# Last attention of a four-layer model: exponentials summed tile by tile, placed between two maxima on VectorE

### What is the reference?

```python
def _L3_attn_ref(hidden_states, scaling, qkv_w, qkv_b, o_w, o_b):
    ...
    xq = xq * scale[None, None, None, :]
    xk = jnp.repeat(xk, rep, axis=2)
    xv = jnp.repeat(xv, rep, axis=2)
    scores = jnp.einsum('bqhd,bkhd->bhqk', xq, xk)
    probs = jax.nn.softmax(scores.astype(jnp.float32), axis=-1).astype(xq.dtype)
    out = jnp.einsum('bhqk,bkhd->bqhd', probs, xv)
    out = out.reshape(B, S, H * D)
    return out @ o_w.T + o_b
```

### Which lines change?

DVE's addition of a group's two tiles becomes two additions of one tile, one ahead of each of the group's two reductions of maxima. GpSimd's addition is split by tile as well, each part after DVE's of the same tile. An exponential waits for the sums of the tile that had its slot, where it waited for those of both tiles of the group. The join is split: DVE joins the first head's two accumulators, GpSimd the second head's, right after its last two sums of the job.

```diff
     def pe_sum(self, e, ji):
...
-        e.wait_ge(*self.joined(ji + 1))
+        e.wait_ge(*self.joined0(ji + 1))
+        e.wait_ge(*self.joined1(ji + 1))
...
     def act_exp(self, e, ji, kt):
         n = 16 * ji + kt
         if n >= 4:
             e.wait_ge(*self.pv(n - 3))
-            if kt % 2 == 0:
-                e.wait_ge(*self.acc0(n // 2 - 1))
-                e.wait_ge(*self.acc1(n // 2 - 1))
+            e.wait_ge(*self.acc0(n - 3))
+            e.wait_ge(*self.acc1(n - 3))
...
     def dve(self, e):
...
                 if g == self.SUM and ji:
                     self.dve_join(e, ji - 1)
-                self.dve_sum(e, *((ji, g - 1) if g else (ji - 1, 7)))
+                self.dve_sum(e, *((ji, 2 * g - 2) if g else (ji - 1, 14)))
                 if g == self.LOW and ji + 2 < 32:
                     self.dve_low(e, ji + 2)
                 (j0, u0), (j1, u1) = self.max_units(ji, g)
                 self.dve_max(e, j0, u0)
+                self.dve_sum(e, *((ji, 2 * g - 1) if g else (ji - 1, 15)))
                 if g == self.INVERT and ji:
                     self.dve_invert(e, ji - 1)
                 self.dve_max(e, j1, u1)
...
-    def dve_sum(self, e, ji, g):
+    def dve_sum(self, e, ji, kt):
...
-        ac, p, n = self.AC[ji % 2][:, :, 0, :], self.PTB[g % 2][:, :, 0, :], 8 * ji + g
+        ac, p, n = self.AC[ji % 2][:, kt % 2, 0, :], self.PTB[kt // 2 % 2][:, kt % 2, 0, :], 16 * ji + kt
...
-        e.wait_ge(*self.exp(2 * n + 2))
-        if g:
-            e.wait_ge(*self.acc0(n))
+        e.wait_ge(*self.exp(n + 1))
+        if kt >= 2:
+            e.wait_ge(*self.acc0(n - 1))
             e.tensor_tensor(ac, ac, p, ALU.add).then_inc(self.acc0.sem)
...
     def dve_join(self, e, ji):
...
-        e.wait_ge(*self.acc0(8 * ji + 8))
-        e.wait_ge(*self.acc1(8 * ji + 8))
-        e.tensor_tensor(ac[:, 0, :, :], ac[:, 0, :, :], ac[:, 1, :, :], ALU.add).then_inc(self.joined.sem)
+        e.wait_ge(*self.acc0(16 * ji + 16))
+        e.tensor_tensor(ac[:, 0, 0, :], ac[:, 0, 0, :], ac[:, 1, 0, :], ALU.add).then_inc(self.joined0.sem)
...
     def pool(self, e):
...
-                self.pool_sum(e, *((ji, g - 1) if g else (ji - 1, 7)))
+                self.pool_sum(e, *((ji, 2 * g - 2) if g else (ji - 1, 14)))
+                self.pool_sum(e, *((ji, 2 * g - 1) if g else (ji - 1, 15)))
+                if not g and ji:
+                    self.pool_join(e, ji - 1)
...
+    def pool_join(self, e, ji):
+
+        ac = self.AC[ji % 2]
+        e.wait_ge(*self.acc1(16 * ji + 16))
+        e.tensor_tensor(ac[:, 0, 1, :], ac[:, 0, 1, :], ac[:, 1, 1, :], ALU.add).then_inc(self.joined1.sem)
```

More of the change, by code:

```diff
@@ L2486, in __init__ @@
         self.pv = k.counter("l3_pv", 512)
-        self.acc0 = k.counter("l3_sums_vector", 256)
-        self.acc1 = k.counter("l3_sums_gpsimd", 256)
-        self.joined = k.counter("l3_sums_joined", 32)
+        self.acc0 = k.counter("l3_sums_vector", 512)
+        self.acc1 = k.counter("l3_sums_gpsimd", 512)
+        self.joined0 = k.counter("l3_sums_joined_vector", 32)
+        self.joined1 = k.counter("l3_sums_joined_gpsimd", 32)
         self.ou = k.counter("l3_outputs", 32)
@@ L2814, in dve @@
                     self.ln.dve_stats(e, ji // 8 - 1, ji % 8 - 1, 2)
-        self.dve_sum(e, 31, 7)
+        self.dve_sum(e, 31, 14)
+        self.dve_sum(e, 31, 15)
         self.dve_join(e, 31)
@@ L2852, in dve_top @@
         e.tensor_reduce(self.NM[ji % 2], self.PM[ji % 2], AX.X, ALU.max, negate=True).then_inc(self.top.sem)
-    def dve_sum(self, e, ji, g):
+    def dve_sum(self, e, ji, kt):
         if ji < 0:
             return
-        ac, p, n = self.AC[ji % 2][:, :, 0, :], self.PTB[g % 2][:, :, 0, :], 8 * ji + g
-        if not g and ji >= 2:
+        ac, p, n = self.AC[ji % 2][:, kt % 2, 0, :], self.PTB[kt // 2 % 2][:, kt % 2, 0, :], 16 * ji + kt
+        if not kt and ji >= 2:
             e.wait_ge(*self.den(ji - 1))
-        e.wait_ge(*self.exp(2 * n + 2))
-        if g:
-            e.wait_ge(*self.acc0(n))
+        e.wait_ge(*self.exp(n + 1))
+        if kt >= 2:
+            e.wait_ge(*self.acc0(n - 1))
             e.tensor_tensor(ac, ac, p, ALU.add).then_inc(self.acc0.sem)
@@ L2898, in pool, with pool_sum @@
             for g in range(self.GROUPS):
-                self.pool_sum(e, *((ji, g - 1) if g else (ji - 1, 7)))
+                self.pool_sum(e, *((ji, 2 * g - 2) if g else (ji - 1, 14)))
+                self.pool_sum(e, *((ji, 2 * g - 1) if g else (ji - 1, 15)))
+                if not g and ji:
+                    self.pool_join(e, ji - 1)
                 if g == self.MULTIPLY and ji:
                     self.pool_divide(e, ji - 1)
-        self.pool_sum(e, 31, 7)
+        self.pool_sum(e, 31, 14)
+        self.pool_sum(e, 31, 15)
+        self.pool_join(e, 31)
         self.pool_divide(e, 31)
-    def pool_sum(self, e, ji, g):
+    def pool_sum(self, e, ji, kt):
         if ji < 0:
             return
-        ac, p, n = self.AC[ji % 2][:, :, 1, :], self.PTB[g % 2][:, :, 1, :], 8 * ji + g
-        if not g and ji >= 2:
+        ac, p, n = self.AC[ji % 2][:, kt % 2, 1, :], self.PTB[kt // 2 % 2][:, kt % 2, 1, :], 16 * ji + kt
+        if not kt and ji >= 2:
             e.wait_ge(*self.den(ji - 1))
         e.wait_ge(*self.acc0(n + 1))
-        if g == self.LOW - 1 and ji + 2 < 32:
+        if kt == 2 * self.LOW - 2 and ji + 2 < 32:
             e.wait_ge(*self.qlow(ji + 3))
-        if g:
-            e.wait_ge(*self.acc1(n))
+        if kt >= 2:
+            e.wait_ge(*self.acc1(n - 1))
             e.tensor_tensor(ac, ac, p, ALU.add).then_inc(self.acc1.sem)
```

### Where does the old version spend its time?

The page is one execution under the profiler, slowest core; times in us unless marked ns, Lnnn a source line. Parts: engine busy times, 40 slices in busy tenths (PEclk is TensorE's granted clock), DMA queues, the critical chain, the costliest instruction groups (busy, mean ns, idle before and its releaser), DMA issues.

```text
span 2722.0 us, 40185 instructions
## 1 busy us (share of the span) xinstructions
PE 2437.7 (90%) x14958; PEld 1138.5 (42%) x14958; DVE 2028.1 (75%) x3139; ACT 1438.3 (53%) x2501; POOL 1052.0 (39%) x664
## 2 busy tenths in 40 slices
PE   6799985988868977896879999999999999999897
PEld 4444444453335654664423333333333333333344
DVE  7887776427879965996578888788878887788542
ACT  5576651627647753775335555455545554455462
POOL 1011110406845531554015555455545555455430
PEclk9899988999989999999899999999999999999999
DMA  5000000010000000000100000000000000000000
GB/s 210 0 1 1 1 1 14 41 42 1 31 16 1 2 32 1 1 1 17 43 1 9 9 5 9 9 9 9 9 5 9 9 9 9 9 9 5 9 1 16
DMA packets 21119, 42.12 MB, mean 15 GB/s; under 512 B 10494, under 2 KB 12670, under 8 KB 19644
## 3 DMA queue, kind: packets, MB, share of 16 engines
q1 hardware_dynamic: 20924, 39.55, 4.1%
HBM read 35.09 MB, written 4.45 MB: 15 GB/s over the span
## 4 chain that ended last, share of the span: by engine, by line
PE 62%; DVE 28%; issue 6%; ACT 3%; POOL 0%; DMA 0%; DVEq 0%; POOLq 0%; ACTq 0%; SPq 0%
PE PS L2642 13%; PE PS L2633 12%; PE PS L1239 6%; DVE NR L2846 5%; PE PS L2603 5%; DVE W L2864 2%; DVE WK L2191 2%; PE PS L673 2%; PE PS L674 2%; PE PS L672 2%; DVE NR L274 2%; PE PS L1221 2%; DVE WK L2167 2%; DVE WK L271 1%; DVE WK L2174 1%
## 5 line engine op out<-in xcount | busy, mean ns | idle before, releaser
L2846 DVE TENSOR_REDUCE NR<-PS 128x2 f32<-128x1024 f32 x512 | 626.1, 1223 | 208.6 <-PE PS L2604 208.5
L2742 ACT ACTIVATE WK<-PS 128x1024 f32<-128x1024 f32 x512 | 496.6, 1022 | 486.0 <-PE PS L2633 411.1
L2917 POOL TENSOR_TENSOR W<-W,WK 128x1024 f32<-128x1024 f32 x224 | 527.2, 2353 | 477.0 <-DVE W L2864 408.0
L2642 PE MATMUL PS<-WK,W 128*64 128x512 f32 x2048 | 494.1, 603 | 0.0
L2633 PE MATMUL PS<-WK 64*128 64x512 f16 (+1 forms) x4096 | 484.0, 376 | 0.0
L2864 DVE TENSOR_TENSOR W<-W,WK 128x1024 f32<-128x1024 f32 x224 | 283.8, 1267 | 14.7 <-ACT WK L2742 14.6
L2633 PEld LDWEIGHTS PS<-WK 64*128 64x128 f16 (+1 forms) x4096 | 198.9, 94 | 219.3 <-ACT WK L2742 6.5
L2642 PEld LDWEIGHTS PS<-WK,W 128*64 128x64 f32 x2048 | 124.1, 136 | 249.2 <-issue 173.3
L2603 PE MATMUL PS<-WK 64*128 64x512 f16 x512 | 196.2, 383 | 30.5 <-DVE NR L2846 28.9
L2604 PE MATMUL PS<-WK 64*128 64x512 f16 x512 | 196.2, 383 | 0.0
L2206 POOL TENSOR_TENSOR WK<-WK,W 128x512 f32<-128x512 f32 x64 | 113.3, 1792 | 176.1 <-DVE WK L2151 93.8
(11 more groups left out here) (368 smaller groups left out, 4269.9 us busy)
## 6 DMA issues: line engine op xcount, KB each, us to landing
XB<-l_rdens SPq DMA_DIRECT2D x62, 128.0 KB, 2.8
W<-in_mw SPq DMA_DIRECT2D x8, 512.0 KB, 12.2
W<-in_l2w SPq DMA_DIRECT2D x1, 3114.0 KB, 11.5
W<-in_f1w SPq DMA_DIRECT2D x1, 2816.0 KB, 18.8
W<-in_l3w SPq DMA_DIRECT2D x1, 2816.0 KB, 9.8
W<-in_f3w SPq DMA_DIRECT2D x1, 2816.0 KB, 10.3
W<-in_mw SPq DMA_DIRECT2D x8, 256.0 KB, 12.4
la_second_tables<-W SPq DMA_DIRECT2D x1, 2048.0 KB, 6.2
```

Source lines behind the costliest of these rows:

```text
L2642: m = e.matmul(k.PS[64 * i:64 * i + 64, 4, :], self.V[:, kt, g, :], self.PTB[kt // 2 % 2][:, kt % 2, i, :], start=kt == 0, stop=kt == NT - 1)
L2742: e.activation(self.PTB[kt // 2 % 2][:, kt % 2, :, :], self.k.PS[:, 2 * (kt % 2):2 * (kt % 2) + 2, :], ACT.Exp, scale=1.0 / 64).then_inc(s ...
L2846: e.tensor_reduce(self.PM[ji % 2][:, u // 4, :, u % 4], self.k.PS[:, 6:8, :], AX.X, ALU.max).then_inc(self.maxes.sem)
L2917: e.tensor_tensor(ac, ac, p, ALU.add).then_inc(self.acc1.sem)
```

### How long did it take before?

| what | value |
|---|---|
| time, median of 3 | 2725.47 us (2725.35 to 2728.55) |
| profiled execution, its own time | 2723.75 us |
| its span | 2722.0 us |
| granted PE clock, mean | 0.959 |
| PE busy | 2437.7 us, 90% |
| DVE busy | 2028.1 us, 75% |
| ACT busy | 1438.3 us, 53% |
| POOL busy | 1052.0 us, 39% |
| copies of a job's output (line 2748), first and last start | 1440.5 and 2563.4 us |

### What was expected?

The last attention was taken as bound by TensorE, which waits 14.3 us for VectorE's reductions; nearly all goes, less a few, about 11 us: 2725.5 - 11 = 2714.5, forecast 2715 us, within 2707 to 2725 in 8 cases of 10.

### Did it help?

New time over old: 0.9935, so faster.

| what | before | after |
|---|---|---|
| time, median | 2725.41 us (2724.69 to 2728.55, 4 runs) | 2707.56 us (2706.32 to 2710.01, 4 runs) |
| profiled execution, its own time | 2723.75 us | 2706.32 us |
| its span | 2722.0 us | 2704.5 us |
| granted PE clock, mean | 0.959 | 0.959 |
| PE busy | 2437.7 us | 2432.9 us |

The ratio is 0.9935, 95% interval 0.992 to 0.9951: faster by 17.7 us of 2725.4, with 13.4 and 21.8 us as the bounds.

What follows compares the result with a forecast made beforehand.

Steps and rivals of the forecast that it cites:

- the kernel is bound by TensorE: In the last attention TensorE sets the pace; a usual group of two tiles takes 4.13 us.
- its waits for reductions are the gain: Over 1110 us of the last attention TensorE waits 14.3 us for VectorE's reductions, 44 times; nearly all of it goes.
- the loss sat in one place: Two-tile addition, 1.22 us, and low part of the queries, 0.60 us, stand in a row ahead of a reduction.
- a one-tile addition holds VectorE 0.60 us: VectorE's addition of 512 elements holds it as long as the low part; with a 1.14 us reduction the path is 1.74 us.
- usual groups keep TensorE's pace: VectorE's 1.74 us between reductions fits matmuls 1.95 and 2.18 us apart, with 0.2 and 0.4 us to spare.
- The sum: 14.3 us less a few, about 11 us, 2715 us: TensorE's waits in the last attention, less a few brought back, give about 11 us: 2725.5 - 11 = 2714.5 us.
- 0.07 us more VectorE time per group would bring some waits back: At places with more work, the added VectorE time returns a few of the 14.3 us, leaving about 11 us gain.
- the finer slot waits and GpSimd's join give nothing by themselves: Wider slot waits and GpSimd's join lie off TensorE's path and by themselves gain nothing.
- The way to a slower kernel: Additions beside GpSimd's exceed 0.85 us; each of 256 groups loses 0.05 us, 13 us in all: 2738 us; slower, chance 0.10.

### Why the kernel became faster, and where the prediction was right or wrong

**The main cause: half of VectorE's addition no longer stands ahead of a reduction that TensorE waits for.** With both one-tile additions put back ahead of the first reduction the kernel took 2728.65 us; with the new placement alone, the join and the slot waits as before the change, it took 2707.1 us, as against 2707.56 with the whole change and 2725.41 before (2723.9 when the kernel before was run again beside these two). A regular job, one without layer-norm statistics and without a VectorE held up by GpSimd, went from 35.58 to 35.17 us.

**That the kernel is bound by TensorE, and that its waits for reductions are the gain.** Right. After the change the chain through a regular job is TensorE from end to end, at 35.17 us a job.

**That the loss sat in one place, VectorE's addition and the low part of the queries (a subtraction of 128x512, once a job) in a row.** Wrong for over a third of it in regular jobs, and for most of the waits listed. This place was 0.26 us of the 0.41 us a regular job gained. The other 0.15 us were in the group before, where the row maxima and the addition stand ahead of a reduction. With half an addition left out at the low part only, a regular job took 35.32 us: 0.26 less than 35.58, 0.15 over 35.17. The chain of waits of the kernel before shows this second place too (from 2118.46 to 2122.28 a reduction, the row maxima, the addition and a reduction), but the prediction took VectorE to enter it once a job. Nor were the listed 14.3 us of waits mostly at the low part: with half an addition left out there, 9.3 us remained. Taken job by job in the trace before, 17 jobs have one wait of 0.19 us each, 3.3 us in all, and 12 jobs have the other 27 waits, 11.0 us; 6.6 us of these are in the six jobs with layer-norm statistics.

**That a one-tile addition holds VectorE 0.60 us and usual groups keep TensorE's pace.** Right where GpSimd is out of the way: 2113.80 to 2114.40 is 0.60 us. The mean of these additions in the stretch of the last attention is 0.764 us, because many start while GpSimd's addition runs; the 0.2 us that usual groups had to spare still covered it.

**The sum: 14.3 us less a few, about 11 us, 2715 us.** This is the term that was mis-sized. The measured gain is 17.7 us by the ratio (13.4 to 21.8). The median, 2707.56 us, lies 0.6 us inside the range of 2707 to 2725, and two of the four runs, 2706.32 and 2706.55 us, lie below it, so it took some luck. The distances between job outputs fell by 15.4 us, the listed waits by 11.7 (14.3 to 2.6). The missing 3.7 us are in the 17 jobs with one listed wait each: they became 6.3 us shorter, while their listed waits fell by just 2.6. In the other 12 jobs the distances and the waits both fell by 9.1 us. So the list of waits prices the loss of a regular job at 0.19 us where the distances show 0.41, and the forecast took its total as the whole loss.

Read by the distances, 29 jobs times 0.41 us are 11.9 us. This is near the 11 us forecast, but by accident, as 11.0 of the 14.3 us that the forecast started from were waits in jobs of the other kind. The other 3.5 us are what those jobs gained beyond that, and the prediction never looked at them by themselves. Six jobs in which VectorE takes layer-norm statistics ahead of the addition went from 36.67 and 36.22 us to between 35.49 and 35.65, which is 2.8 us beyond the regular gain. How much the statistics cost them was shown on the kernel before: taken at the end instead, they shortened each of these jobs by 0.64 us, 3.8 us in all, and the kernel by 5.2 us by the ratio (2.5 to 7.6). Some more jobs were long because GpSimd's division waited for its transfer and then held up VectorE's two-tile addition, 2.29 us long in the job of 36.65 us, which took 35.22 us after; another job, regular before, was hit after the change (35.97 us). These come and go between runs, and they weren't varied by themselves. What the spans differ beyond the jobs, 2.1 us, has no cause that was shown; the first output copy alone moved between 1438.0 and 1446.8 us in kernels that differ only in the last attention.

**That 0.07 us more VectorE time per group would bring some waits back.** 2.6 us of waits were left, all in jobs that aren't regular; whether any of them comes from the added time wasn't tested.

**That the finer slot waits and GpSimd's join give nothing by themselves.** Right: with both undone the time is 2707.1 us. ScalarE's wait for GpSimd had been 70.6 us before and 3.3 after, and that did not matter. The split join even made VectorE's part longer, 1.65 us on average for one head beside GpSimd's join, where the join of both heads had taken 1.22.

**The way to a slower kernel, one-tile additions that take over 0.85 us beside GpSimd's.** It didn't come in this kernel, where the mean is 0.764 us. The mechanism is real, though, and dearer than its price of 13 us: with GpSimd's additions whole, VectorE's took 1.133 us on average and the kernel 2816.43 us, 109 us over the change. So the split on GpSimd, which brings nothing where both of VectorE's additions stand ahead of the reduction (2728.65 us), is what makes the new placement possible. The whole two-tile addition moved between the reductions, without any split, took 2756.46 us.

### What carries over to other kernels?

Where one engine feeds a buffer that another must free, look at what stands in a row ahead of each freeing instruction, in the special iterations most of all (row maxima, statistics, joins); cutting an uncritical instruction in two and moving half behind the freeing one can take the stall away at a small price, here 0.07 us of VectorE's time for each addition cut. Before moving work, look at what follows it on the other engines, above all on GpSimd beside VectorE: work moved behind the reduction gave -18 us with both engines' additions cut by tile, +31 with neither cut and the whole addition moved, and +91 with only VectorE's cut. Take the price of a stall from the distance between two marks of the loop, since a list of waits can show only part of it, and count the waits by iteration before taking their total for the ordinary one.

### What did the runs show of the hardware?

A VectorE addition or subtraction of 128x512 with both inputs in SBUF that met a GpSimd addition already running ended some 0.55 us after it, as if held until then. In the kernel after the change VectorE's join took 1.74 us:

```profile
2126.39 1.74 DVE L2875 TENSOR_TENSOR W<-W 128x512 f32<-128x512 f32 x1
```

beside GpSimd's:

```profile
2126.31 1.26 POOL L2932 TENSOR_TENSOR W<-W 128x512 f32<-128x512 f32 x1
```

GpSimd ended at 2127.57 and VectorE at 2128.13, 0.56 us later; it was 0.55 us with GpSimd's additions whole and with the addition moved whole, while an addition of this size undisturbed takes 0.68 us in all. In those kernels VectorE's took 1.92 and 1.93 us. The reductions out of PSUM stayed between 1.17 and 1.23 us whatever GpSimd did. Before the change the same showed once in a while. GpSimd's division, late behind its transfer:

```profile
2262.18 1.27 POOL L2929 TENSOR_TENSOR WK<-WK,XB 128x512 f32<-128x512 f32 x1 [1.77 <-DMA XB<-l_rdens]
```

and VectorE's addition beside it:

```profile
2262.24 2.29 DVE L2864 TENSOR_TENSOR W<-W,WK 128x1024 f32<-128x1024 f32 x1
```

This one is twice as long, 1.22 us undisturbed, and ended 1.08 us after GpSimd's.

The Trainium skill, "SBUF — State Buffer", section "Who interferes with whom", states that a VectorE instruction with two SBUF inputs contends with a GpSimd instruction that reads SBUF. It calls their shared port pair an exclusive lock, and it states that the order of issue decides who blocks. The traces agree for a VectorE instruction that comes second: 0.68 us alone, 1.92 us behind GpSimd. The same section states that a tensor_reduce never contends on this chip, and here too the traces agree, with no reduction above 1.23 us beside GpSimd.
